# A last layer moved to whole numbers in bf16, its scales, roundings and bias moved to other engines

## The chip, the cores and the metric

One core of one Trainium2 chip. Times are device microseconds (us) of one execution of the kernel; lower is better. The kernel works on its own core alone and shares nothing.

## The reference, cut to what matters

Four stages add to `x` (8 batches of 512 tokens of 256 numbers, f32): a pruned attention, an FFN with FP4 blocks, a linear attention with layer norms, and the last layer, which is what the change is about. Its scales are one number for each token and one for each output channel:

```
scale = clip(max(abs(x)), 1e-8) / 127
x_q = round(x / scale)
out = matmul(x_q, w_q.T) * x_scale * w_scale.T + bias
x = x + tanh(g_ffn[1]) * out
```

The numbers in `x_q` and `w_q` are whole, from -128 to 127.

## The kernel before, in words

Up to about 750 us the kernel projects and attends. The rest is the feed stage (function `feed`), in which the tokens run in 16 units of 256 tokens through a pipeline six turns deep: in turn i the engines work on units i to i-5 at once (`u0` to `u5`). A turn is one call of `turn(i)` on each engine, with an order written out by hand, and semaphores count units. Each engine takes its instructions in that order, so a wait holds up all behind it.

In turn i, TensorE (PE) turns unit i's normed tokens (L1502), makes the next unit's attention output (`first_product`, L1474 and L1481), the gate and up products (L1522), turns and multiplies the hidden numbers of unit i-1 (L1531, L1481), makes unit i-2's linear attention, and for unit `u4` = i-4 turns the rounded numbers `q8` (L1605) and makes the last layer's product: a bf16 row of biases (L1614) and four f32 matmuls, which the profile shows as eight, against the weights `w.w8` that hold the whole numbers times the channel scale and the gate. The weight load of each matmul is a record of its own (PEld).

VectorE (DVE) does in turn i, among others: the sum `r4` of unit i-4 and its statistics (L1886 to L1893), then for `u5` the largest number of each token (L1901), the scale `sc8` (L1903), its reciprocal `iv8` (L1905), the rounding (L1908, two instructions) and the scaled whole numbers `q8` (L1914, two), then `rb` (L1924), the refined roots (L1778 to L1786) and the FP4 blocks of the hidden numbers (`h_start`, L1857 on) and of the tokens (`x_start`, `x_round`, L1830 to L1837). `output` (L1879) adds the last product in PSUM to `r4` and follows `x_round`. It frees the PSUM bank `w_ps`, in which the next `first_product` starts.

ScalarE (ACT) empties PSUM: the eight gate and up parts (`leave`, L1659), the turned tiles (L1646, L1670, L1694, L1725), and norms with Identity (L1624): `xn` at the start of a turn, `n4` (the last layer's input, L1700) after the magnitude L1637. GpSimd (POOL) has two powers a turn, `rs_a` and `rs_b` (L1467, L1470), and is else idle. Its loop takes `rs_a` of a turn and then `rs_b`:

```
for i in range(TURNS_A):
    e.wait_ge(s_ve_a, i + 1)
    e.tensor_tensor(rs_a ...)
    if i < TURNS_B:
        e.wait_ge(s_ve_b, i + 1)
        e.tensor_tensor(rs_b ...)
```

Before the first product, DVE splits two rows of biases into three bf16 parts each (`split_biases`, L1735 to L1752), and PE waits for them at `s_const`. After turn 15 no new unit comes in, and five turns more empty the pipeline.

Of the kernel before, what the change touches and what calls it, by code (L numbers as in the profile page):

```python
# [96 lines left out]
class Early:  # L97


    def __init__(self, m):  # L100
        self.wt = m.sb("wt", [P, 6, DC, D])
        self.wq1 = m.sb("wq1", [P, DC, D])
        self.cols = m.sb("cols", [P, 4, DC])
        self.bqw = m.sb("bqw", [P, DC, P])
        self.blk, self.ones = m.sb("blk", [P, P]), m.sb("ones", [P, P])
        self.x_in = m.two("x_in", [P, TT, D])
        self.c_in = m.two("c_in", [P, TT, D])
        self.s_x = [m.sem(f"x{p}") for p in range(2)]
        self.s_c = [m.sem(f"c{p}") for p in range(2)]

        self.s_evac, self.s_bias, self.s_bqw = m.sem("w_evac"), m.sem("bias_cols"), m.sem("bqw")
# [90 lines left out]
def prepare(m, a, w, ey, tiles, bank):  # L202
# [6 lines left out]
    s_gate, s_turned, s_order = m.sem("gate"), m.sem("w_turned"), m.sem("bias_order")  # L209
# [64 lines left out]
    def tensor(e):  # L274
        def turn(n):
            k = TURNS.index(n)
            e.wait_ge(s_w[n], 48 if n in (WK1, WV1) else 16)
            if k >= 4:
                e.wait_ge(ey.s_evac, k - 3)
            elif k == 3:  # L280
                e.wait_ge(ey.s_bias, 1)
            for oc in range(DC):
                for ic in range(DC):
                    ins = e.transpose(bank[k % 4][:, ic * D + oc * P:ic * D + oc * P + P],
                                      wn[:, n, oc, ic * P:ic * P + P], w.ident[:, :])
            ins.then_inc(s_turned, 1)

        def bias_columns():
            e.wait_ge(s_order, 1)
# [49 lines left out]
    def vector(e):  # L339
        dv = w.dve  # L340

        def bias_order():
            e.memset(ey.ones[:, :], 1.0).then_inc(ey.s_ones, 1)
            e.wait_ge(s_small, 64)
            for n in range(2):
                ins = e.tensor_copy(brow2[:, n].rearrange("a (c d h) -> a c h d", c=DC, d=DK),
                                    brow[:, n].rearrange("a (c h d) -> a c h d", c=DC, d=DK))
            ins.then_inc(s_order, 1)
# [6 lines left out]
        def bias_operand():  # L355
# [4 lines left out]
            ins.then_inc(ey.s_bqw, 1)  # L360
# [184 lines left out]
def project(m, a, w, ey, scr, bank, fp4):  # L545
# [126 lines left out]
    def tensor(e):  # L672
# [10 lines left out]
        def fill(s):  # L683
# [87 lines left out]
    def vector(e):  # L771
# [33 lines left out]
        def fill(s):  # L805
# [91 lines left out]
    def scalar(e):  # L897
# [19 lines left out]
        def fill(s):  # L917
# [423 lines left out]
def feed(m, a, out, w, scr, at):  # L1341
# [46 lines left out]
    rb, z, zg, n4, q8 = (m.sb(x, [P, N, D]) for x in ("rb3", "z3", "zg3", "n43", "q8"))  # L1388
    r4 = [m.sb(f"r4{n}", [P, N, D]) for n in range(3)]
    am8, iv8, sc8 = (m.sb(x, [P, N]) for x in ("am8", "iv8", "sc8"))  # L1390
    q8T = m.sb("q8T", [P, DC, U])
# [9 lines left out]
    s_set, s_const, s_dve = m.sem("feed_set"), m.sem("feed_const"), m.sem("feed_dve")  # L1401

# [53 lines left out]
    def gpsimd(e):  # L1456
        e.memset(ones16[:, :], 1.0).then_inc(s_set, 1)
        e.memset(bias16[:, :, :], 0.0).then_inc(s_set, 1)
        e.memset(half[:, :, :], -0.5).then_inc(s_set, 1)
# [3 lines left out]
        e.wait_ge(s_set, 6)  # L1463
# [8 lines left out]
    def tensor(e):  # L1472
        def bias_row(dst, n, first=False, last=False):
            return e.matmul(dst.rearrange("p (n d) -> p n d", n=N), ones16[:, :],  # L1474
                            bias16[:, n].unsqueeze(1).to_broadcast([65, N, D]), start=first, stop=last)
# [9 lines left out]
        def first_product(u):  # L1485
# [9 lines left out]
            bias_row(w_ps, 0, first=True)  # L1495
# [46 lines left out]
        def turn(i, opened=False):  # L1542
# [57 lines left out]
            if u4 is not None:  # L1600
                e.wait_ge(s_dve_q, u4 + 1)
# [3 lines left out]
                turned(tr[1], q8).then_inc(s_pe_q8T, 1)  # L1605
# [15 lines left out]
    def scalar(e):  # L1621
# [110 lines left out]
    def vector(e):  # L1732
        dv = Tally(s_dve)

        def split_biases():  # L1735
            bias = rows[0:65, BO:B8 + 1:B8 - BO]
# [12 lines left out]
            e.wait_ge(s_set, 6)  # L1749
# [39 lines left out]
        def variances_a(i):  # L1789
            e.wait_ge(s_set, 6)  # L1790
# [84 lines left out]
        def output(u):  # L1875
# [3 lines left out]
            e.tensor_tensor(flat(o_b[u % 2][:, :, :]), w_ps, flat(r4[u % 3][:, :, :]), ALU.add).then_inc(s_dve_out, 1)  # L1879

        def turn(i):
# [17 lines left out]
            if u5 is not None:  # L1899
# [3 lines left out]
                e.tensor_scalar(sc8[:, :], am8[:, :], 1e-8, 1.0 / 127.0, ALU.max, ALU.mult).then_inc(*dv.up())  # L1903
                e.wait_ge(*dv.now())
                e.reciprocal(iv8[:, :], sc8[:, :]).then_inc(*dv.up())  # L1905
                e.wait_ge(*dv.now())
# [44 lines left out]
        return (split_biases, first_sum, first_stats, variances_a, roots_a, variances_b, roots_b, x_start, x_round,  # L1951
# [8 lines left out]
def run(nc, whole, w, pr, fp4, pj, at, fd):  # L1960
# [6 lines left out]
    with ExitStack() as ctx:  # L1967
# [171 lines left out]
        def _(e):  # L2139
# [30 lines left out]
            (split_biases, first_sum, first_stats, variances_a, roots_a, variances_b, roots_b, x_start, x_round,  # L2170
             h_start, h_over, h_round, h_scaled, turn) = fd.vector(e)
            for z in range(at.last):
# [4 lines left out]
                if n == 5:  # L2177
                    split_biases()
# [55 lines left out]
```

## Time and profile before

| | us |
|---|---|
| median of 3 runs | 1261.91 (1260.28 to 1264.85) |
| the profiled execution, its own time | 1260.05 |
| its span, first to last instruction | 1258.3 |
| busy in the span: PE, DVE, ACT, POOL | 1036.8, 1041.8, 886.3, 120.2 |

Busy times are sums of records of one engine; the idle time of an engine that sets no end costs nothing. The mean granted TensorE clock was 0.974 of the full one. Start times in the rows count from the start of the span. "issue" is time for which the profile shows no wait.

### The profile page before, as it was taken

The page shows a single profiled execution, that of the slowest core. Times are in us where ns is not written, and L with a number is a line of the kernel's source. Part 1 is how long each engine was busy: PE and PEld are TensorE (multiplying, and loading weights), DVE is VectorE, ACT ScalarE, POOL GpSimd, SP SyncE. Part 2 cuts the span into 40 slices and gives each one's busy share as a digit, 9 for nine tenths or more (in the row PEclk, how much of TensorE's full clock was granted, in tenths as well). Part 3 has the DMA queues.
Part 4 walks back from the last instruction along what each step waited for, and adds up shares of the span by engine and source line. Part 5 has one row for each costly group of instructions (what it writes and reads, how often), then busy time and mean ns, then how long its engine had stood idle before and what let it go on. Part 6 is the DMA issues. An engine that isn't in the chain of part 4 may idle for free.

```text
span 1258.3 us, 17793 instructions
## 1 busy us (share of the span) xinstructions
PE 1036.8 (82%) x5688; PEld 504.5 (40%) x5688; DVE 1041.8 (83%) x2103; ACT 886.3 (70%) x1977; POOL 120.2 (10%) x128
## 2 busy tenths in 40 slices
PE   6869999967777767777777777898999999999985
PEld 4635566621111111111111112346667666766663
DVE  5987677788888888888888887347999999999965
ACT  5335566589999999999999996664555555554532
POOL 2161031110000000000000000001111111111111
PEclk9989999989999999999999999898999999999987
DMA  9713354042120222221113201010012111110000
GB/s 301 170 58 110 110 125 145 18 118 44 32 43 19 39 43 44 44 43 32 39 22 75 43 18 52 9 43 26 26 34 59 40 37 34 52 41 26 18 17 34
DMA packets 77888, 71.78 MB, mean 57 GB/s; under 512 B 13738, under 2 KB 71396, under 8 KB 77796
## 3 DMA queue, kind: packets, MB, share of 16 engines
q1 hardware_dynamic: 77796, 70.65, 21.4%
q8 instruction: 46, 0.75, 0.3%
q14 instruction: 46, 0.38, 0.1%
HBM read 42.83 MB, written 27.28 MB: 56 GB/s over the span
## 4 chain that ended last, share of the span: by engine, by line
PE 42%; ACT 35%; DVE 11%; issue 9%; SPq 1%; DMA 1%; POOL 0%; ACTq 0%; DVEq 0%
ACT ea L1301 18%; ACT prob L1315 15%; PE ps_a L1522 12%; PE ps_b L1481 6%; PE ps_c L1481 4%; PE ps_v L1481 2%; PE ps_a L1502 2%; DVE nmax L1202 2%; PE ps_a L1531 2%; PE ps_v L1174 1%; PE ps_c L1158 1%; PE ps_b L714 1%; PE ps_b L739 1%; PE ps_b L1125 1%; PE ps_b L1577 1%
## 5 line engine op out<-in xcount | busy, mean ns | idle before, releaser
L1301 ACT ACTIVATE ea<-ps_a,nmax 128x512 f32<-128x512 f32 x512 | 363.3, 750 | 85.1 <-DVE nmax L1202 85.1
L1202 DVE TENSOR_REDUCE nmax<-ps_a 128x2 f32<-128x1024 f32 x256 | 313.6, 1225 | 52.9 <-PE ps_a L1125 51.6
L1315 ACT ACTIVATE prob<-ps_b 128x1024 f32<-128x1024 f32 x214 | 236.7, 1106 | 0.0
L1125 PE MATMUL ps_b<-q_st,k_st 52*128 52x512 f16 x512 | 106.2, 391 | 138.7 <-ACT prob L1315 129.5
L1125 PEld LDWEIGHTS ps_b<-q_st,k_st 52*128 52x128 f16 x512 | 26.3, 93 | 364.9 <-ACT prob L1315 303.8
L1522 PE MATMUL ps_a<-wgu,xT 128*128 128x352 f32 x512 | 164.6, 466 | 2.6 <-ACT xT L1646 2.4
L1174 PE MATMUL ps_v<-prob,v_in 128*16 128x512 f32 x1024 | 135.1, 599 | 11.6 <-DVE att L1269 11.6
L1158 PE MATMUL ps_c<-ea,rz 128*32 128x512 f32 x1024 | 137.2, 608 | 0.0
L1301 ACT ACTIVATION_READ_ACCUMULATOR ea<-ps_a,nmax 128x1 f32 x512 | 137.0, 268 | 0.0
L1522 PEld LDWEIGHTS ps_a<-wgu,xT 128*128 128x128 f32 x512 | 94.5, 192 | 50.5 <-issue 5.3
L1659 ACT ACTIVATE ea<-ps_a 128x352 f32<-128x352 f32 x128 | 59.7, 466 | 76.8 <-PE ps_a L1522 76.8
L1125 PE MATMUL ps_a<-k_st,q_st 48*128 48x512 f16 x512 | 98.9, 382 | 2.0 <-ACT ea L1301 2.0
L1481 PE MATMUL ps_b<-wdn,hT 128*128 128x256 f32 (+1 forms) x384 | 97.1, 392 | 0.0
L1467 POOL TENSOR_TENSOR rs_a<-ve_a,half 128x4 f32<-128x4 f32 x20 | 20.2, 1012 | 657.5 <-DVE ve_a L1792 657.5
L1250 DVE MAX8 top<-rank 128x8 f32<-128x512 f32 x112 | 76.6, 684 | 0.2
L1256 DVE MATCH_REPLACE8 rank<-top,rank 128x512 f32<-128x512 f32 x112 | 75.7, 676 | 0.0
L1481 PEld LDWEIGHTS ps_b<-wdn,hT 128*128 128x128 f32 (+1 forms) x384 | 66.6, 189 | 21.9 <-issue 15.9
L1312 ACT ACTIVATE prob<-ps_b 128x512 f32<-128x512 f32 x84 | 45.6, 597 | 31.2 <-PE ps_b L1125 31.2
L1470 POOL TENSOR_TENSOR rs_b<-ve_b,half 128x4 f32<-128x4 f32 x19 | 38.9, 2045 | 260.7 <-DVE ve_b L1808 260.7
L1830 DVE SCALAR_TENSOR_TENSOR ea<-ea 128x512 f32<-128x512 f32 (+1 forms) x32 | 36.9, 1154 | 11.4 <-ACT ea L1641 6.7
L1174 PEld LDWEIGHTS ps_v<-prob,v_in 128*16 128x16 f32 x1024 | 17.5, 94 | 65.5 <-issue 61.6
L1158 PEld LDWEIGHTS ps_c<-ea,rz 128*32 128x32 f32 x1024 | 20.2, 108 | 50.5 <-issue 50.5
(275 smaller groups left out, 1660.9 us busy)
## 6 DMA issues: line engine op xcount, KB each, us to landing
k_scr<-k_p SPq DMA_DIRECT2D x24, 256.0 KB, 2.8
q_scr<-q_p SPq DMA_DIRECT2D x24, 256.0 KB, 2.6
q_st<-q_scr SPq DMA_DIRECT2D x32, 192.0 KB, 4.7
k_st<-k_scr SPq DMA_DIRECT2D x32, 192.0 KB, 5.0
c_in<-in_ctx SPq DMA_DIRECT2D x8, 512.0 KB, 4.3
x_in<-in_x SPq DMA_DIRECT2D x8, 512.0 KB, 4.6
v_scr<-v_s SPq DMA_DIRECT2D x8, 512.0 KB, 3.2
v_in<-v_scr SPq DMA_DIRECT2D x16, 256.0 KB, 3.2
```

The costliest lines, as they stand in the source:

```text
L1125: return e.matmul(bank, left[b][o:o + rows, r, t * P:t * P + P], right[b][o:o + rows, r], start=True, stop=True)
L1158: e.matmul(ps_c[32 * j:32 * j + 32, :], rz[:, n % TT, n // TT, j], ea[g % RING][:, j], start=(n == 0), stop=(n == GROUPS - 1)).then_inc(s_ ...
L1174: e.matmul(ps_v[32 * j:32 * j + DK, :], v_in[u % 2][:, t, o:o + DK], at.prob[g % RING][:, j], start=(t == 0), stop=(t == TT - 1)).then_inc ...
L1202: e.tensor_reduce(nmax[u % 2][:, t].rearrange("p (h r) -> p r h", h=2)[:, r], ps_a[:, z % 2 * 2:z % 2 * 2 + 2], AX_X, ALU.max, negate=True ...
L1250: e.max(top[:, :], rank[:, :]).then_inc(*dv.up())
L1256: e.match_replace(rank[:, :], top[:, :], rank[:, :], NEG).then_inc(*dv.up())
L1301: e.activation(ea[c % RING][:, g % 4], ps_a[:, g % 4], ACT.Exp, bias=nmax[u % 2][:, t, n:n + 1], accum_out=tot[u % 2][:, t, n:n + 1]).then ...
L1312: e.activation(dst[:, h], ps_b[:, h], ACT.Exp).then_inc(done, 1)
L1315: e.activation(dst, ps_b[:, :, :], ACT.Exp).then_inc(s_prob, 1)
L1481: ins = e.matmul(dst[:, t * D:t * D + D], left(c, t), right(c), start=False, stop=(last and t == N - 1 and c == chunks[-1]))
L1522: ins = e.matmul(gu[:, q % 2, 0:HALF_F], xT[:, c, t * P:t * P + P], w.wgu[:, c, k * HALF_F:(k + 1) * HALF_F], start=(c == 0), stop=(c == D ...
L1659: e.activation(dst[:, t, k % 2 * HALF_F:(k % 2 + 1) * HALF_F], gu[:, q % 2, 0:HALF_F], func).then_inc(s_act_gu, 1)
```

## The change

For the last layer: the token scale is left out of `q8`, which becomes whole numbers in bf16, and the weights, still f32 with their scale, are split once into three bf16 parts `w8_p` by GpSimd. PE turns `q8` with four bf16 matmuls against a bf16 identity, and makes the last product of twelve bf16 matmuls (two token halves, two chunks, three parts) with no bias row. ACT makes the two roundings, at the very start of its turn: two Identity instructions of 256 columns with scale `iv8` and bias 1.5*2^23, and one of 512 with bias minus that. DVE keeps the maximum, scale (now double-buffered) and reciprocal; its `output` becomes two scalar_tensor_tensor of 256 columns, product times token scale plus `r4`. GpSimd adds the bias to `r4`, one tensor_tensor of 128x512 f32 for each unit, in its loop between `rs_a` and `rs_b`, once `n4` has read `r4`. The one row of biases that is left to split is half as wide. Three semaphores of the preparation become one, with the same order of waits.

The diff, cut to its core:

```diff
     def gpsimd(e):
...
+        po = w.pool
+        e.tensor_copy(ident16[:, :], ident[:, :]).then_inc(*po.up())
+        e.wait_ge(w.s_w8, 1)
+        for n in range(3):
+            e.tensor_copy(w8_p[:, n], w.w8[:, :, :]).then_inc(*po.up())
+            e.wait_ge(*po.now())
+            if n < 2:
+                e.tensor_tensor(w.w8[:, :, :], w.w8[:, :, :], w8_p[:, n], ALU.subtract).then_inc(*po.up())
+                e.wait_ge(*po.now())
...
         for i in range(TURNS_A):
-            p = i % 2
+            p, u4 = i % 2, unit(i - 4)
             e.wait_ge(s_ve_a, i + 1)
             e.tensor_tensor(rs_a[p][:, :, :], ve_a[p][:, :, :], half[:, :, :], ALU.pow).then_inc(s_rs_a, 1)
+            if u4 is not None:
+                e.wait_ge(s_act_n4, u4 + 1)
+                e.tensor_tensor(r4[u4 % 3][:, :, :], r4[u4 % 3][:, :, :],
+                                rows[:, B8].unsqueeze(1).to_broadcast([P, N, D]), ALU.add).then_inc(s_pool_r4, 1)
             if i < TURNS_B:
                 e.wait_ge(s_ve_b, i + 1)
                 e.tensor_tensor(rs_b[p][:, :, :], ve_b[p][:, :, :], half[:, :, :], ALU.pow).then_inc(s_rs_b, 1)
...
     def tensor(e):
             if u4 is not None:
-                e.wait_ge(s_dve_q, u4 + 1)
+                if u4 == 0:
+                    e.wait_ge(s_set, 8)
+                e.wait_ge(s_act_q, 2 * u4 + 2)
                 if u1 is not None:
                     e.wait_ge(s_act_hT, 3 * u1 + 2)
                 e.wait_ge(s_act_q8T, u4)
-                turned(tr[1], q8).then_inc(s_pe_q8T, 1)
+                for c in range(DC):
+                    for t in range(N):
+                        ins = e.matmul(tr[1][:, c * U + t * P:c * U + t * P + P], q8[:, t, c * P:c * P + P],
+                                       ident16[:, :], start=True, stop=True)
+                ins.then_inc(s_pe_q8T, 1)
...
-                bias_row(w_ps, 1, first=True)
                 e.wait_ge(s_act_q8T, u4 + 1)
-                products(w_ps, lambda c, t: q8T[:, c, t * P:t * P + P], lambda c: w.w8[:, c],
-                         range(DC)).then_inc(s_pe_last, 1)
+                for t in range(N):
+                    for c in range(DC):
+                        for n in range(3):
+                            ins = e.matmul(w_ps[:, t * D:t * D + D], q8T[:, c, t * P:t * P + P], w8_p[:, n, c],
+                                           start=(c == 0 and n == 0), stop=(c == DC - 1 and n == 2))
+                ins.then_inc(s_pe_last, 1)
...
     def scalar(e):
         def turn(i):
+            if u5 is not None:
+                e.wait_ge(s_dve_q, u5 + 1)
+                for t in range(N):
+                    ins = e.activation(n4[:, t], n4[:, t], ACT.Identity, scale=iv8[:, t:t + 1], bias=to_whole[:, 0:1])
+                ins.then_inc(s_act_q, 1)
+                e.wait_ge(s_act_q, 2 * u5 + 1)
+                e.wait_ge(s_pe_q8T, u5)
+
+                e.activation(q8[:, :, :], n4[:, :, :], ACT.Identity, bias=to_whole[:, 1:2]).then_inc(s_act_q, 1)
             if u0 is not None:
                 x_normal(u0)
...
             if u4 is not None:
                 e.wait_ge(s_nb_a, i + 1)
-                e.wait_ge(s_dve_q, u4)
+                e.wait_ge(s_act_q, 2 * u4)
                 normal(n4, r4[u4 % 3], rs_a[p], nb_a[p], 1).then_inc(s_act_n4, 1)
...
     def vector(e):
-        def split_biases():
-            bias = rows[0:65, BO:B8 + 1:B8 - BO]
+        def split_bias():
+            bias = rows[0:65, BO]
...
-            e.tensor_tensor(flat(o_b[u % 2][:, :, :]), w_ps, flat(r4[u % 3][:, :, :]), ALU.add).then_inc(s_dve_out, 1)
+            e.wait_ge(s_pool_r4, u + 1)
+            for t in range(N):
+                ins = e.scalar_tensor_tensor(out=o_b[u % 2][:, t], in0=w_ps[:, t * D:t * D + D],
+                                             scalar=sc8[u % 2][:, t:t + 1], in1=r4[u % 3][:, t], op0=ALU.mult,
+                                             op1=ALU.add)
+            ins.then_inc(s_dve_out, 1)
...
-                e.reciprocal(iv8[:, :], sc8[:, :]).then_inc(*dv.up())
-                e.wait_ge(*dv.now())
-                for t in range(N):
-                    e.tensor_scalar(n4[:, t], n4[:, t], iv8[:, t:t + 1], ROUND, ALU.mult, ALU.add).then_inc(*dv.up())
                 e.wait_ge(*dv.now())
                 if u5:
-                    e.wait_ge(s_pe_q8T, u5)
-
-                for t in range(N):
-                    ins = e.tensor_scalar(q8[:, t], n4[:, t], ROUND, sc8[:, t:t + 1], ALU.subtract, ALU.mult)
-                ins.then_inc(s_dve_q, 1)
+                    e.wait_ge(s_act_q, 2 * u5 - 1)
+                e.reciprocal(iv8[:, :], sc8[u5 % 2][:, :]).then_inc(s_dve_q, 1)
```

## Rows read from the trace of the kernel before

**Rows 1.** Stretches: us, then busy us (x) of PE, PEld, DVE, ACT, POOL; PEclk, DMA, GB/s

```profile
927.98:1182.93 254.95, 251.01 (x1091) 179.13 (x1089) 240.27 (x510) 133.43 (x290) 33.29 (x20) 1.00 0.13 38
```

**Rows 2.** Timeline of PE in one steady turn: start us, us, instruction, [idle before <-releaser]

```profile
1074.36 0.60 PE L1502 MATMUL ps_a<-ident,q 128*128 128x128 f32 x4
...
1078.93 0.39 PE L1474 MATMUL ps_c<-bias,ones 65*128 65x512 bf16 x1
1079.16 1.89 PE L1481 MATMUL ps_c<-w,q8T 128*128 128x256 f32 x8
1080.89 0.60 PE L1502 MATMUL ps_a<-ident,xg 128*128 128x128 f32 x4
1081.88 0.38 PE L1474 MATMUL ps_c<-bias,ones 65*128 65x512 bf16 x1 [0.40 <-issue]
```

**Rows 3.** Timeline of DVE, the same turn

```profile
1068.00 0.17 DVE L1905 RECIPROCAL iv<-sc 128x2 f32<-128x2 f32 x1
...
1069.38 0.68 DVE L1924 TENSOR_TENSOR rb<-ps_b,rows 128x512 f32<-128x512 f32 x1
...
1070.84 1.62 DVE L1857 TENSOR_TENSOR ea<-ea 128x1408 f32<-128x1408 f32 x1
...
1078.41 0.69 DVE L1830 SCALAR_TENSOR_TENSOR ea<-ea 128x512 f32<-128x512 f32 x1
...
1079.86 0.69 DVE L1837 TENSOR_TENSOR xg<-xg,xs 128x512 f32<-128x512 f32 x1
1081.09 0.69 DVE L1879 TENSOR_TENSOR o_b<-ps_c,r 128x512 f32<-128x512 f32 x1 [0.54 <-PE ps_c L1481]
```

**Rows 4.** Timeline of ACT, the same turn

```profile
1068.92 0.47 ACT L1659 ACTIVATE ea<-ps_a 128x352 f32<-128x352 f32 x1 [0.29 <-PE ps_a L1522]
1070.96 1.09 ACT L1624 ACTIVATE xn<-r,nb_a,rs_a 128x256 f32<-128x256 f32 x2 [1.58 <-DVE nb_a L1786]
...
1077.53 1.07 ACT L1624 ACTIVATE n<-r,nb_a,rs_a 128x256 f32<-128x256 f32 x2
```

**Rows 5.** Timelines of POOL and DVE; for L479 its line view (ns min/median/max)

```profile
57.93 1.53 POOL L479 TENSOR_TENSOR gn<-gn,fs 128x384 f32<-128x384 f32 x1
...
54.62 0.56 DVE L461 TENSOR_SCALAR fm<-gn 128x768 uint32<-128x768 uint32 x1
...
58.80 1.08 DVE L461 TENSOR_SCALAR fm<-gn 128x768 uint32<-128x768 uint32 x1
...
L479 POOL TENSOR_TENSOR gn<-gn,fs x8: 839/1038/1882, 57.9 to 79.8; 128x384 f32<-128x384 f32 x8
...
1057.50 2.32 POOL L1470 TENSOR_TENSOR rs_b<-ve_b,half 128x4 f32<-128x4 f32 x1 [14.75 <-DVE ve_b L1808]
```

**Rows 6.** Timeline of DVE, two scalar_tensor_tensor with a PSUM operand

```profile
76.28 0.84 DVE L833 SCALAR_TENSOR_TENSOR x<-rows,c,ps_v 128x256 f32<-128x256 f32 x2
```

**Rows 7.** Timeline of turn 4's start, PE

```profile
902.80 0.66 PE L1502 MATMUL ps_a<-ident,xg 128*128 128x128 f32 x4 [0.63 <-DVE xg L1837]
```

**Rows 8.** The chain of waits, the first of eight bias-splitting steps, and what follows the last

```profile
755.26 0.34 DVE ea L1739
...
758.91 0.39 PE ps_c L1474
```

**Rows 9.** Timeline of all engines, the last 20 us

```profile
1238.20 1.01 POOL L1470 TENSOR_TENSOR rs_b<-ve_b,half 128x4 f32<-128x4 f32 x1 [3.89 <-DVE ve_b L1808]
1238.43 1.08 ACT L1624 ACTIVATE n<-r,nb_a,rs_a 128x256 f32<-128x256 f32 x2
...
1244.81 0.17 DVE L1905 RECIPROCAL iv<-sc 128x2 f32<-128x2 f32 x1
...
1246.33 1.12 PE L1502 MATMUL ps_a<-ident,q 128*128 128x128 f32 x4 [5.75 <-DVE q L1914]
...
1248.13 3.73 PE L1481 MATMUL ps_c<-w,q8T 128*128 128x256 f32 x8 [0.26 <-ACT q8T L1694]
...
1252.98 1.99 PE L1481 MATMUL ps_c<-w,q8T 128*128 128x256 f32 x8
```

More of the change, by code:

```diff
@@ L109, in __init__ @@
         self.s_c = [m.sem(f"c{p}") for p in range(2)]
-        self.s_evac, self.s_bias, self.s_bqw = m.sem("w_evac"), m.sem("bias_cols"), m.sem("bqw")
+        self.s_evac, self.s_bias = m.sem("w_evac"), m.sem("bias")
         self.s_rows, self.s_rows2 = m.sem("rows"), m.sem("rows2")
@@ L288, in bias_columns @@
         def bias_columns():
-            e.wait_ge(s_order, 1)
+            e.wait_ge(ey.s_bias, 1)
             for n in range(2):
@@ L1387, in feed @@
     sq = m.sb("sq3", [P, N, D])
-    rb, z, zg, n4, q8 = (m.sb(x, [P, N, D]) for x in ("rb3", "z3", "zg3", "n43", "q8"))
+    rb, z, zg, n4 = (m.sb(x, [P, N, D]) for x in ("rb3", "z3", "zg3", "n43"))
+    q8 = m.sb("q8", [P, N, D], BF16)
     r4 = [m.sb(f"r4{n}", [P, N, D]) for n in range(3)]
-    am8, iv8, sc8 = (m.sb(x, [P, N]) for x in ("am8", "iv8", "sc8"))
-    q8T = m.sb("q8T", [P, DC, U])
+    am8, iv8 = (m.sb(x, [P, N]) for x in ("am8", "iv8"))
+    sc8 = m.two("sc8", [P, N])
+    q8T = m.sb("q8T", [P, DC, U], BF16)
     o_b = m.two("o_b", [P, N, D])
@@ L1457, in gpsimd @@
         e.memset(ones16[:, :], 1.0).then_inc(s_set, 1)
-        e.memset(bias16[:, :, :], 0.0).then_inc(s_set, 1)
-        e.memset(half[:, :, :], -0.5).then_inc(s_set, 1)
+        e.memset(bias16[:, :], 0.0).then_inc(s_set, 1)
         e.memset(mv_a[:, :, :, :], 1.0).then_inc(s_set, 1)
@@ L1462, in gpsimd @@
         e.memset(mv_b[:, :, :, 1], 1.0).then_inc(s_set, 1)
-        e.wait_ge(s_set, 6)
+        for n, x in enumerate((ROUND, -ROUND)):
+            e.memset(to_whole[:, n:n + 1], x).then_inc(s_set, 1)
+        e.wait_ge(s_set, 7)
+        po = w.pool
[7 more added lines that the diff above has]
+                e.wait_ge(*po.now())
+        e.memset(half[:, :, :], -0.5).then_inc(s_set, 1)
+        e.wait_ge(s_set, 8)
         for i in range(TURNS_A):
-            p = i % 2
+            p, u4 = i % 2, unit(i - 4)
             e.wait_ge(s_ve_a, i + 1)
             e.tensor_tensor(rs_a[p][:, :, :], ve_a[p][:, :, :], half[:, :, :], ALU.pow).then_inc(s_rs_a, 1)
+            if u4 is not None:
+                e.wait_ge(s_act_n4, u4 + 1)
+                e.tensor_tensor(r4[u4 % 3][:, :, :], r4[u4 % 3][:, :, :],
+                                rows[:, B8].unsqueeze(1).to_broadcast([P, N, D]), ALU.add).then_inc(s_pool_r4, 1)
             if i < TURNS_B:
@@ L1472, in tensor, with bias_row @@
     def tensor(e):
-        def bias_row(dst, n, first=False, last=False):
+        def bias_row(dst):
             return e.matmul(dst.rearrange("p (n d) -> p n d", n=N), ones16[:, :],
-                            bias16[:, n].unsqueeze(1).to_broadcast([65, N, D]), start=first, stop=last)
+                            bias16[:, :].unsqueeze(1).to_broadcast([65, N, D]), start=True, stop=False)
         def products(dst, left, right, chunks, last=True):
@@ L1494, in first_product @@
             e.wait_ge(s_ldx[p], 48 * (u // 2 + 1))
-            bias_row(w_ps, 0, first=True)
+            bias_row(w_ps)
             products(w_ps, lambda c, t: att[p][:, c, t * P:t * P + P], lambda c: w.wo[:, c],
@@ L1748, in split_biases @@
             e.wait_ge(*dv.now())
-            e.wait_ge(s_set, 6)
+            e.wait_ge(s_set, 7)
             for n in range(3):
@@ L1902, in turn @@
                 e.wait_ge(*dv.now())
[L1903 to L1908 removed]
+                if u5 >= 2:
+                    e.wait_ge(s_dve_out, u5 - 1)
+                e.tensor_scalar(sc8[u5 % 2][:, :], am8[:, :], 1e-8, 1.0 / 127.0, ALU.max, ALU.mult).then_inc(*dv.up())
                 e.wait_ge(*dv.now())
                 if u5:
[L1911 to L1915 removed]
+                    e.wait_ge(s_act_q, 2 * u5 - 1)
+                e.reciprocal(iv8[:, :], sc8[u5 % 2][:, :]).then_inc(s_dve_q, 1)
                 if i > UNITS:
@@ L1949, in turn @@
                 first_stats(i + 1)
-        return (split_biases, first_sum, first_stats, variances_a, roots_a, variances_b, roots_b, x_start, x_round,
+        return (split_bias, first_sum, first_stats, variances_a, roots_a, variances_b, roots_b, x_start, x_round,
                 h_start, h_over, h_round, h_scaled, turn)
@@ L2169, in _ @@
                     scale_w8()
-            (split_biases, first_sum, first_stats, variances_a, roots_a, variances_b, roots_b, x_start, x_round,
+            (split_bias, first_sum, first_stats, variances_a, roots_a, variances_b, roots_b, x_start, x_round,
              h_start, h_over, h_round, h_scaled, turn) = fd.vector(e)
@@ L2177, in _ @@
                 if n == 5:
-                    split_biases()
+                    split_bias()
                 if n == 8:
```

26 lines of the change are left out of this document (15 added, 11 removed).

## The prediction

> **What bounds the kernel now.** I read the stretches first, since the change lies almost wholly in the feed stage. From the fifth to the fifteenth turn of TensorE (PE) ten turns take 254.95 us, 25.50 each, in which PE is busy for 251.01 and VectorE (DVE) for 240.27 [rows 1]. ScalarE (ACT) has 133.43, half, and GpSimd (POOL) 33.29. So two engines are nearly full, and taking work from one is worth no more than the distance to the other. Next the timelines of one steady turn, for the instruction at which either waits. DVE waits once, 0.54 us, for PE's last product, then runs `output` (L1879); PE waits 0.40 for that output, as it frees the bank [rows 2, 3]. A turn is thus one loop: last product, output, first product of the next turn, all of PE's work. DVE finishes `x_round` at 1080.55, before PE comes for it at 1080.89. PE ends last, with DVE some 0.4 us ahead of it. The first and the last record of the turn are rows; DVE's other instructions follow one another with nothing but small gaps.
>
> **PE's loop after the change.** Removed: the bias row, 0.23 start to start (1078.93 to 1079.16), and eight f32 records of 256 columns, 1.73 start to start (1079.16 to 1080.89) [rows 2]. Those are 0.216 each. The bias row shows that bf16 passes 512 columns in the time that f32 takes for one record of 256, so 256 bf16 columns cost 0.108 and twelve cost 1.30. That saves 0.43, and 0.23 with the row. The four turned tiles of `q8`, 0.60 with the latency of the last, 0.43 by columns (four of half of 0.216), become four of 128 bf16 columns: 0.22 by columns, and no more than 0.43 if their weight loads set the pace. I take 0.24, a saving of 0.20, since all else in bf16 here goes by columns. Together 0.86. But `output` grows: two scalar_tensor_tensor with a PSUM operand took 0.84 [rows 6] against 0.69 [rows 3], and both PE and DVE wait through it: +0.15. PE's loop becomes 25.50 - 0.86 + 0.15 = 24.79; bounds 24.6 (output no longer than now) and 25.0 (turned tiles no cheaper).
>
> **DVE's loop.** Between the reciprocal at 1068.00 and `rb` at 1069.38 lie the four tensor_scalar; with them gone `rb` starts some 0.1 after the reciprocal: -1.29 [rows 3]. Output +0.15. New is POOL's add of the bias to `r4`. It waits for `n4`, which ends at 1078.60 [rows 4], while DVE is in L1830, with two SBUF operands [rows 3]. Two more such, L1833 and L1837, are due before `x_round` is over. The early stage shows what that means: POOL's L479 of 384 columns held up an L461 of DVE, 1.08 us instead of 0.56, so 0.52 lost, though the POOL instruction takes 0.84 alone. And the tiny `rs_b` took 2.32 instead of 1.01 next to a long DVE instruction, ending 0.87 after that one: it got in between two of them [rows 5]. So the add will get in after L1830 and hold up L1833. Its length: 0.84 (shortest) to 1.04 (median) for 384 columns is 1.12 to 1.38 for 512; I take 1.2, and what DVE loses is 0.32 shorter, as above: 0.9. Bounds are 0, if they don't meet, and 1.9, the longest L479 in the trace. DVE's loop, now 25.50 less its wait of 0.54, 24.96, becomes 24.96 - 1.29 + 0.15 + 0.9 = 24.72. PE stays the bound by a hair: **24.8 us a turn, 0.7 less, 7.0 over ten turns**.
> The Trainium skill (SBUF — State Buffer, "Who interferes with whom") says that a DVE instruction with two SBUF inputs and a GpSimd one that reads SBUF exclude each other, whoever is first holding the ports for the whole instruction. The trace agrees on the exclusion, by the 1.08 above; held for the whole 1.2 it would make the DVE loop 25.0.
>
> **The new work on ACT** is 1.07 us for two instructions of 256 columns [rows 4] and some 0.65 for one of 512, an estimate below those two; beside it ACT is busy for 13.3 of 25.5 us [rows 1]. It stands first in its turn, right where ACT now sits idle for 1.58 before `xn` [rows 4]. `leave` ends at 1069.39, roundings and `q8` would end near 1071.2, `xn` near 1072.3 instead of 1072.05, and DVE reads it only behind L1857 and another instruction of that length, after 1073; PE wants `q8` at 1074.36 [rows 2]. Nothing waits. Less slack is left at `h_start` (L1857): DVE will come for the gates at 1070.84 - 1.14 = 1069.70, ACT gives them at 1069.39 + 0.15 = 1069.54. Costs nothing, just.
>
> **The turns at the edges.** In turn 4 the add is there while the roundings aren't yet, and there PE waits 0.63 for DVE's L1837 [rows 7]: +0.9. Turn 5's start comes 0.86 earlier, the output not being in that loop yet. The biases: eight steps from 755.26 to 758.91, on the chain that ended last [rows 8]; with half the columns I take 1.1 of the 3.65 off (bounds 0, if another engine is right behind, and 1.8). POOL's splitting of the weights, five instructions of 512 columns near 267 us, meets a DVE of that stage with slack: +0.2 (0 to 1). The semaphores that are merged keep their order: 0, as they are covered by the same DVE order; no queue of SP is touched.
>
> **The tail.** POOL takes its work in order. In turn 18 `rs_b` starts at 1238.20 and is on the path to the end; now the add stands ahead of it and waits for `n4`, whose end is 1239.51 [rows 9]. So `rs_b` starts at 1239.55 + 1.2 = 1240.75: **+2.5 us, a new wait**. Behind it is DVE's root, then `z`, then all of the end. The steady turns don't have it: `n4` ends at 1078.60 and the next `rs_b` starts 25.50 after 1057.50, at 1083.0 [rows 4, 5]. Turns 15 and 16 are still PE's: -0.2 for the turned tiles each, +0.15 for one output: -0.25. From the reciprocal's end at 1244.98 to the end: rounding and `q8` on ACT 1.8 instead of 1.3; turned tiles 0.7 instead of 1.12, at half the clock (512 columns at 1.2 GHz and the 0.27 that the row has beyond its columns): even. Then `n4` and the maximum as before, roundings again +0.5; turned -0.2 or even; the last products. PE's clock is at its lower level for 3.73 of products at 1248.13 and at its upper one for 1.99 at 1252.98 [rows 9], after 5.5 us of work; the new kernel gives it less. At the upper level twelve bf16 take 1.5, at the lower 2.8. The end comes between 0.2 earlier and 1.4 later; I take +0.6. Tail: 2.5 - 0.25 + 0.6 = +2.9.
>
> **Sum:** -7.0 + 0.9 - 0.86 - 1.1 + 0.2 + 2.9 = -4.9 (rounded). The profiled execution took 1260.05, its span plus 1.75, so 1255.1 of that kind; against the median, 1261.91, 1.9 higher, it is **1257.0**. A difference of 0.3%, 3.8 us, is about what a measurement of this kernel can tell.
>
> **Rivals.**
> *The lock costs all that DVE won.* If POOL holds DVE for its whole 1.2, DVE's loop is 25.02, 0.5 less a turn: -4.8 + 1.2 - 0.86 - 1.1 + 0.2 + 2.9 = -2.5, 1259.4, within 0.3%. Against: the 0.52 for 0.84, and nothing in the rows for it. The Trainium skill's rule (SBUF — State Buffer, same section) speaks for this case. A wait of DVE at `h_start` would come to the same. With a cold clock at the end as well, 1260. Chance 0.30, with mixtures around.
> *The lock costs more: slower.* If the add takes 1.9, as the longest L479 did, or is met by DVE twice, the loop is 25.73, +0.2 a turn: 2.3 + 1.9 - 0.2 - 1.1 + 0.2 + 2.9 = +6.0, 1268. The place is L1833 of each turn. It decides once DVE loses over 1.7 us per add. For: three DVE instructions with two SBUF operands in a row. Against: after L1837 come PSUM readers. Chance 0.12.
> *The bf16 product isn't cheaper.* A weight load's record is 0.16 on the mean, 179.13 over 1089 [rows 1]; twelve of them, all exposed, would add 2.0 a turn: 26.8 instead of 25.50, 13 + 0.9 + 1.1 - 1.1 + 0.2 + 2.9, 1279. Against: with PE busy for 251 of 255 us, today's loads are hidden. Chance 0.02.
>
> **Numbers.** Forecast 0.56, nearly all of it over 0.3% faster; same 0.34; slower 0.13 with the spread of the medians. The range takes in 24.6 a turn below and the first rival with a cold end above, and 1.5 for the medians on either side: 1253.0 to 1262.5. The other two lie outside.
>
> **What would show it.** Ten turns in 248 us, PE busy over 98% of them; L1833's form of 512 columns 0.9 longer than 0.69; the start of `rs_b` in turn 18 set by POOL's add and not by `ve_b`; the first product near 757.8. Wrong if DVE no longer waits for the last product at `output`, if ACT's rounding sits in PE's path in steady turns, or if twelve bf16 records take over 1.5 us start to start.

## The result, and the profile after

The changed kernel takes 1256.88 us (median; 1253.83 to 1263.56) against 1261.88 (1259.77 to 1265.2) of the kernel before beside it: ratio 0.9966, 95% interval 0.995 to 0.9982, 5.0 us less where 4.9 were forecast. A second comparison gave 1257.43 and 0.9971 (0.9955 to 0.9987). The profiled execution took 1260.15, one of the longer ones, and hardly differs from that of before, 1260.05; so its total says nothing and it has to be read by stretches. The marks are the starts of the turned `xg` on PE (`x_T`), one a turn:

```
stretch                                before    after     difference   forecast
start to turn 0                        781.08    783.11    +2.03        -0.9
turn 0 to turn 3                        98.40     98.58    +0.18         0
turn 3 to turn 4                        23.32     24.27    +0.95        +0.9
turn 4 to turn 5                        25.02     24.26    -0.76        -0.86
turn 5 to turn 15                      255.11    249.23    -5.88        -7.0
turn 15 to the end of the span          75.37     78.95    +3.58        +2.9
```

Stretches of the changed kernel, ten turns (us, busy us of PE, PEld, DVE, ACT, POOL, then clock, DMA share, GB/s):

```profile
906.83:1155.92 249.09, 245.31 (x1121) 172.07 (x1121) 238.88 (x479) 149.70 (x321) 48.87 (x30) 1.00 0.13 40
```

It answers to [rows 1]. A turn is 24.9 instead of 25.5. PE has 5.7 us less, ACT 16 more, and DVE only 1.4 less though four of its instructions a turn are gone: POOL's adds and the longer `output` have taken most of that back. The timeline of one steady turn, all engines, shows where:

```profile
1067.58 0.17 DVE L1956 RECIPROCAL iv<-sc 128x2 f32<-128x2 f32 x1
1067.66 0.69 DVE L1965 TENSOR_TENSOR rb<-ps_b,rows 128x512 f32<-128x512 f32 x1
...
1068.85 1.08 ACT L1715 ACTIVATE n<-n,to_whole,iv 128x256 f32<-128x256 f32 x2
...
1069.96 0.72 ACT L1720 ACTIVATE q<-n,to_whole 128x512 bf16<-128x512 f32 x1
...
1073.93 0.39 PE L1633 MATMUL ps_a<-ident,q 128*128 128x128 bf16 x4
1074.15 4.26 PE L1505 MATMUL ps_b<-wdn,hT 128*128 128x256 f32 x16
...
1076.70 0.68 DVE L1872 SCALAR_TENSOR_TENSOR ea<-ea 128x512 f32<-128x512 f32 x1
1076.97 1.54 POOL L1490 TENSOR_TENSOR r<-r,rows 128x512 f32<-128x512 f32 x1 [9.13 <-ACT n L1657]
1077.41 1.64 DVE L1875 SCALAR_TENSOR_TENSOR xg<-ea 128x512 f32<-128x512 f32 x1
1078.35 1.48 PE L1648 MATMUL ps_c<-w_p,q8T 128*128 128x256 bf16 x12
1079.09 0.69 DVE L1879 TENSOR_TENSOR xg<-xg,xs 128x512 f32<-128x512 f32 x1
1079.84 0.66 PE L1526 MATMUL ps_a<-ident,xg 128*128 128x128 f32 x4
1079.87 0.87 DVE L1923 SCALAR_TENSOR_TENSOR o_b<-ps_c,sc,r 128x256 f32<-128x256 f32 x2
1080.84 0.38 PE L1498 MATMUL ps_c<-bias,ones 65*128 65x512 bf16 x1 [0.35 <-issue]
```

`rb` starts 0.08 after the reciprocal, where four roundings stood between them [rows 3]. The second of the two rounding instructions of `x_round` (L1875, L1833 before) takes 1.64 instead of 0.69, since POOL's add got in behind L1872. `output` has no record of a wait any more: DVE is done with `xg` at 1079.78 and PE's product ends at 1079.83, so the two engines arrive within 0.05 of each other. ("DVE no longer waits" was one of my signs of being wrong. Taken by the record it has come true; but `output` starts 1.52 behind the product's start, as it does in the run placed below, where its wait is on record.) The roundings on ACT are over at 1070.68, and PE takes `q8` at 1073.93 without a wait.

The start of turn 4 on PE, to be held against [rows 7]:

```profile
905.96 0.66 PE L1526 MATMUL ps_a<-ident,xg 128*128 128x128 f32 x4 [1.58 <-DVE xg L1879]
```

The last 25 us, to be held against [rows 9]:

```profile
1233.91 1.09 ACT L1657 ACTIVATE n<-r,nb_a,rs_a 128x256 f32<-128x256 f32 x2
...
1235.08 1.26 POOL L1490 TENSOR_TENSOR r<-r,rows 128x512 f32<-128x512 f32 x1 [5.15 <-ACT n L1657]
1236.30 1.02 POOL L1494 TENSOR_TENSOR rs_b<-ve_b,half 128x4 f32<-128x4 f32 x1
...
1242.91 0.17 DVE L1956 RECIPROCAL iv<-sc 128x2 f32<-128x2 f32 x1
...
1246.40 2.72 PE L1648 MATMUL ps_c<-w_p,q8T 128*128 128x256 bf16 x12 [0.78 <-ACT q8T L1736]
1247.31 1.26 POOL L1490 TENSOR_TENSOR r<-r,rows 128x512 f32<-128x512 f32 x1 [4.13 <-ACT n L1657]
1247.99 0.61 DVE L1952 TENSOR_SCALAR sc<-am 128x2 f32<-128x2 f32 x1
...
1252.12 2.72 PE L1648 MATMUL ps_c<-w_p,q8T 128*128 128x256 bf16 x12 [0.78 <-ACT q8T L1736]
```

`rs_b` of turn 18 follows the add without a gap, and the add follows `n4`: the new wait. Two things I had not forecast stand below it: the scale (L1952, two numbers a row) takes 0.61 instead of 0.17 beside the next add, and both of the last products run at 2.72, where twelve such records take 1.48 in the steady turns; before, only the first of the two was at the lower level.

The +2.03 ahead of turn 0 goes with PE's clock: granted 0.83 of full speed between 760 and 780 us, against 1.00 in the trace of before. From PE's first bias row to turn 0 the trace of before takes 22.17 us, this one 25.07, and the second profile of the changed kernel, with 0.98 granted there, 22.18; in it turn 0 is at 779.82, 1.3 earlier than before.

### The profile page after: what moved, and what is told of

Its sections match the earlier page's. It is cut to its first block, busy times and chain, and to the rows that moved or that the text cites. A ratio compares the mean times of both kernels' runs of the same rounds, so it can differ in the third digit from the quotient of the medians.

```text
span 1258.4 us, 17946 instructions
## 1 busy us (share of the span) xinstructions
PE 1032.9 (82%) x5736; PEld 495.1 (39%) x5736; DVE 1036.3 (82%) x2055; ACT 912.3 (72%) x2025; POOL 148.3 (12%) x152
## 4 chain that ended last, share of the span: by engine, by line
PE 39%; ACT 36%; DVE 13%; issue 10%; SPq 1%; DMA 1%; POOL 0%; DVEq 0%; ACTq 0%
ACT ea L1301 18%; ACT prob L1315 15%; PE ps_a L1546 11%; PE ps_b L1505 6%; PE ps_c L1505 2%; PE ps_v L1505 2%; DVE nmax L1202 2%; PE ps_v L1174 1%; PE ps_a L1526 1%; PE ps_a L1555 1%; PE ps_c L1648 1%; PE ps_b L1125 1%; PE ps_c L1158 1%; PE ps_b L714 1%; PE ps_b L739 1%
## 5 line engine op out<-in xcount | busy, mean ns | idle before, releaser
L1872 DVE SCALAR_TENSOR_TENSOR ea<-ea 128x512 f32<-128x512 f32 (+1 forms) x32 | 36.9, 1154 | 10.6 <-ACT ea L1674 5.9
```

## The experiments

My theory: each of the places at which POOL's add meets something costs what the traces show (0.95 in DVE's loop, 0.9 in turn 4, 2.5 and 0.44 in the tail), the steady turn is set by PE and DVE alike, within 0.1 of each other, and the bf16 product is what makes PE faster. The rivals say that DVE still sets the turn, that other waits stand right behind those named, or that the gain has another source. "Turn" is the period of the starts above in turns 6 to 14; "tail" is turn 15 to the end of the span.

### Without the add, and with fewer parts

no_add leaves out the addition of the layer's bias to `r4`, and `output`'s wait for it:

```
-            if u4 is not None:
-                e.wait_ge(s_act_n4, u4 + 1)
-                e.tensor_tensor(r4[u4 % 3][:, :, :], r4[u4 % 3][:, :, :],
-                                rows[:, B8].unsqueeze(1).to_broadcast([P, N, D]), ALU.add).then_inc(s_pool_r4, 1)
...
-            e.wait_ge(s_pool_r4, u + 1)
```

two_parts leaves the third part of the weights out of the product, and no_add_two leaves out both:

```
-                        for n in range(3):
+                        for n in range(2):
...
-                                           start=(c == 0 and n == 0), stop=(c == DC - 1 and n == 2))
+                                           start=(c == 0 and n == 0), stop=(c == DC - 1 and n == 1))
```

> Leaves out the add of the last layer's bias on GpSimd, and the waits for it. Theory A: in the changed kernel PE's loop and DVE's loop are equal within 0.1 us (24.90 a turn), DVE's through 0.95 us lost in the xg instruction while GpSimd's add holds it. Then a steady turn falls only to 24.80-24.86, xg is back from 1.64 to 0.69, and DVE waits 0.8 us for the last product. Rival B: DVE alone sets the turn; then 23.95. Rival C: PE alone; then 24.90 exactly. In the tail all agree: turn 18's rs_b starts 2.5 us earlier, right after ve_b; the scale of the last unit takes 0.17 instead of 0.61.

> The last product from two of the three bf16 parts, eight matmuls instead of twelve (leaves out the third part of the weights). PE's loop is 0.47 us shorter (four of 0.118). Theory A: the turn stays at 24.84-24.90, as DVE's loop holds it, and PE waits 0.4 longer for x_round. Rival B: the same. Rival C (PE alone): 24.43.

> Both edits at once: no bias add, and two of the three parts (leaves out both). Theory A: now PE's loop of 24.35-24.45 sets the turn, 0.5 less than with either edit alone. Rival B: 23.95. Rival C: 24.43, but then two_parts alone has given that too.

Beside 1260.51 of the kernel before: no_add 1251.51 (ratio 0.9938, 0.9917 to 0.996), two_parts 1256.25 (0.9961, 0.994 to 0.9982), no_add_two 1251.72 (0.9914, 0.9881 to 0.9947). Their turns are 24.90, 24.74 and 24.47. PE in a steady turn of no_add:

```profile
1074.02 1.48 PE L1644 MATMUL ps_c<-w_p,q8T 128*128 128x256 bf16 x12
1075.34 0.60 PE L1522 MATMUL ps_a<-ident,xg 128*128 128x128 f32 x4
1076.52 0.38 PE L1494 MATMUL ps_c<-bias,ones 65*128 65x512 bf16 x1 [0.58 <-issue]
```

and of two_parts:

```profile
1075.78 1.05 PE L1648 MATMUL ps_c<-w_p,q8T 128*128 128x256 bf16 x8
1077.28 0.65 PE L1526 MATMUL ps_a<-ident,xg 128*128 128x128 f32 x4 [0.45 <-DVE xg L1879]
```

These two tell the loops apart. Without the add DVE's `xg` is ready early, PE's `x_T` starts 1.32 after the product, and the turn is still 24.90: PE alone sets it. I was wrong to expect 24.80 to 24.86 for this run; rival C had the 24.90. With the add but four records fewer, PE waits 0.45 for DVE and the turn is 24.74: that is DVE's loop. Here no expectation was met, neither my 24.84 to 24.90 nor rival C's 24.43: the two loops lie further apart than my 0.1, and nearer than C had them. In the changed kernel the first is the longer by 0.16, and the 0.95 that DVE loses costs nothing there. With neither, 24.47 is PE's loop less 0.43 (I had expected 24.35 to 24.45). What leaving out the add brings comes from outside the steady turns: turn 4's period is 23.32 again, and the tail is 75.0 instead of 78.95.

### The width of the bias splitting

The question is what the narrower splitting is worth, and whether it brings on the lower clock behind it. In wide_split, and again in wide_again, the columns of both biases are split and one is used:

```
-            bias = rows[0:65, BO]
+            bias = rows[0:65, BO:B8 + 1:B8 - BO]
```

In pool_split GpSimd takes the same steps behind its splitting of the weights, near 272 us, and VectorE none:

```
+            e.tensor_copy(b_part[:, n], left).then_inc(*po.up())
...
+                e.tensor_tensor(b_rem[:, n], left, b_part[:, n], ALU.subtract).then_inc(*po.up())
...
-                if n == 5:
-                    split_bias()
```

> Only the splitting of the biases is as wide as before (two rows, one of them not used). Theory: the eight steps take 3.65 us again instead of about 2.8, and the first product starts 0.8 us later; whether the end is later by that depends on PE's clock in the 100 us behind it, which I expect to vary from run to run by more. Rival: the narrower split itself brings on the lower clock near 765 us; then this kernel has the full clock there, as the kernel before, and reaches the first full turn 2 us or more earlier.

> The wide split again, timed against the changed kernel of the same job. Theory: only the chain's 0.8 us are lost, 0.5 to 1.5 over the changed kernel. Rival, after the first look (1261.8 against 1256.9): the delay of the first product moves PE's clock as well, and 3 us or more are lost.

> GpSimd splits the bias near 272 us, and VectorE has no splitting at all at 752 us. Theory: the first product comes 2.8 us earlier against the attention's last instructions, unless another wait stands right behind; the end moves by 1.5 to 3 us. Rival (another wait ends last once the split is gone, or the clock eats it): less than 1 us.

wide_split gave 1261.8 (0.9996, 0.9979 to 1.0012). Its profile has the lower clock too (0.80 granted between 760 and 780 us), so the narrower splitting is not what brings that on. It was run again with twelve executions beside twelve of the changed kernel. There wide_again has a median of 1260.29 and 0.9985 (0.9973 to 0.9997), the changed kernel 1257.43 and 0.9971, and pool_split 1257.38 and 0.9969 (0.9955 to 0.9983). So moving the rest away brings nothing. Width costs 1.8 us by the ratios and 2.9 by the medians, with intervals that overlap: the chain's 0.8 fits in, and whether more is lost by the clock, as the rival says, stays open. The chain of waits says what the path gains. In wide_again (start us, us, what):

```profile
755.12 0.34 DVE ea L1781
...
758.43 0.29 DVE bias L1793
...
758.77 0.50 PE ps_c L1498
```

and in the changed kernel:

```profile
755.28 1.09 ACT prob L1312 x2
...
756.42 0.39 PE ps_b L1125
756.80 0.98 PE ps_v L1174 x8
757.79 0.32 PE ps_b L1125 x2
758.11 0.32 PE ps_c L1498
```

DVE's eight steps now end at 757.89, and the chain doesn't pass through them any more: it comes by ACT's exponentials and PE's own records of the attention, ready 0.2 later. So of the 1.1 us that DVE saves, PE's first bias row gains 0.87 (758.04 against 758.91 [rows 8]), and taking the steps away altogether can't bring more.

### The order on GpSimd

In rsb_first the three lines of `rs_b` stand ahead of the add in each turn:

```
+            if i < TURNS_B:
+                e.wait_ge(s_ve_b, i + 1)
+                e.tensor_tensor(rs_b[p][:, :, :], ve_b[p][:, :, :], half[:, :, :], ALU.pow).then_inc(s_rs_b, 1)
             if u4 is not None:
                 e.wait_ge(s_act_n4, u4 + 1)
```

> GpSimd's loop takes rs_b first and the bias add behind it. In the tail rs_b of turn 18 follows ve_b at once: -2.5 us. In the steady turns the add now meets the small root instructions and the 1408-column ones instead of xg: xg is back to 0.69, some other DVE instruction is 0.95 longer; nb_b comes later, and with it z and the third gate part that stands behind z on ACT. If that has slack, the turn stays at 24.90 and turn 4 keeps about 0.9: 2.5 to 3.5 us less in all. If it has none: 24.9 plus up to 0.9 a turn, and the whole is slower by up to 6 us.

1258.74 (0.9984, 0.9972 to 0.9995), where the changed kernel had 0.9971: no gain, where I had expected 2.5 to 3.5 us, though the add is out of the way of L1875 (0.69) and turn 4's period is 23.32. The tail has grown from 78.9 to 81.3. POOL and DVE in turn 16:

```profile
1199.54 2.32 POOL L1490 TENSOR_TENSOR rs_b<-ve_b,half 128x4 f32<-128x4 f32 x1 [12.37 <-DVE ve_b L1850]
1201.83 1.94 POOL L1493 TENSOR_TENSOR r<-r,rows 128x512 f32<-128x512 f32 x1
...
1202.57 1.22 DVE L1820 TENSOR_TENSOR tm<-rs_b 128x4 f32<-128x4 f32 x1
```

The reader of `rs_b`, four numbers a row, comes right behind it and takes 1.22 instead of 0.16, because it now meets the add. So it does in the steady turns, which stay at 24.90 all the same, and in turns 15, 16 and 17; in turn 18 the second instruction behind it is the one held:

```profile
1234.45 1.12 DVE L1824 TENSOR_SCALAR tm<-tm 128x4 f32<-128x4 f32 x1
```

In the drained turns DVE's root is on the path. Measured from turn 15's start, `rs_b` of turns 16, 17 and 18 comes 0.8, 2.3 and 3.3 later than in no_add, and the fourth hold, 0.95, lies behind. Four times about 1 is more than what was won: `rs_b` of turn 18 is 58.18 behind turn 15's start, against 56.85 in the changed kernel. The wait that I had moved away from one root had come back at its readers.

So the add was put one turn later, where a reduction runs beside it, the last unit's behind the loop; placed_two is that kernel without the third part of the weights in the product:

```
-            if u4 is not None:
-                e.wait_ge(s_act_n4, u4 + 1)
-                e.tensor_tensor(r4[u4 % 3][:, :, :], r4[u4 % 3][:, :, :],
+            u5 = unit(i - 5)
+            if u5 is not None:
+                if unit(i - 1) is not None:
+                    e.wait_ge(s_dve_hid, i)
+                e.wait_ge(s_act_n4, u5 + 1)
+                e.tensor_tensor(r4[u5 % 3][:, :, :], r4[u5 % 3][:, :, :],
...
+        e.wait_ge(s_dve_q, UNITS)
+        e.tensor_tensor(r4[(UNITS - 1) % 3][:, :, :], r4[(UNITS - 1) % 3][:, :, :],
...
```

> The changed kernel with GpSimd's add of the bias moved one turn back in GpSimd's order: it stands behind rs_a of the next turn, waits for VectorE's last long gate instruction (so that it falls beside the maximum, which reads one tensor only), and the last unit's add waits for the reciprocal. My theory: the GELU instruction loses nothing (0.69 instead of 1.64), the scale behind the maximum is held by 0.44 instead, as it was in the last turn of the changed kernel; VectorE's loop 24.3; PE's own work keeps the turn at 24.90; turn 4's period back from 24.27 to 23.3 (-0.9); rs_b of turn 18 2.5 earlier; the scale of the last unit 0.17 instead of 0.61 (-0.4). Together -3.8 against the changed kernel: 1253.6. Rival (other waits stand right behind, as with the bias split): the three do not add up and the time is 1255 to 1257.

> The kernel of the run placed, and the last product with two of the three weight parts (the third, the lowest bits of the weights, is left out). My theory: PE's loop is 24.90 - 0.43 = 24.47 and VectorE's, 24.3, is below it, so the turn is 24.47, -4.3 over ten turns against placed: 1249.3. Without the placing, two parts alone gave 24.74, as VectorE set the turn. Rival: the scale is held for longer than 0.44, or the add meets the next instruction too; then VectorE sets the turn at 24.6 to 24.75 and the time is 1251 to 1252.5.

placed: 1251.29 (1250.39 to 1251.9) against 1262.11 of before beside it, ratio 0.9915 (0.99 to 0.993). It computes all that the changed kernel does and beats both. A steady turn, GpSimd, VectorE and PE:

```profile
1066.58 1.62 DVE L1866 TENSOR_REDUCE hs<-ea 128x88 f32<-128x1408 f32 x1
...
1066.62 1.28 POOL L1493 TENSOR_TENSOR r<-r,rows 128x512 f32<-128x512 f32 x1 [2.99 <-DVE ea L1905]
...
1069.72 0.39 PE L1639 MATMUL ps_a<-ident,q 128*128 128x128 bf16 x4
...
1073.23 0.69 DVE L1881 SCALAR_TENSOR_TENSOR xg<-ea 128x512 f32<-128x512 f32 x1
...
1074.14 1.48 PE L1654 MATMUL ps_c<-w_p,q8T 128*128 128x256 bf16 x12
1075.46 0.60 PE L1532 MATMUL ps_a<-ident,xg 128*128 128x128 f32 x4
1075.66 0.88 DVE L1929 SCALAR_TENSOR_TENSOR o_b<-ps_c,sc,r 128x256 f32<-128x256 f32 x2 [1.01 <-PE ps_c L1654]
...
1076.63 0.38 PE L1504 MATMUL ps_c<-bias,ones 65*128 65x512 bf16 x1 [0.58 <-issue]
```

The wait for the gate product (L1905) puts the add beside the TENSOR_REDUCE that takes the maximum of each block of hidden numbers (L1866), not beside the token maximum ahead of the scale, from which my 0.44 came. Neither is longer for it (1.28 and 1.62), DVE now waits 1.01 for PE, and no scale is held. L1881, the rounding step that my expectation calls the GELU instruction, takes 0.69 again. Turns are 24.90, turn 4's period 23.32, the tail 75.1: 0.95 and 3.9 less than in the changed kernel, 4.8 together. The rival, waits right behind, is refuted by that and by the median. The median is 2.3 below my 1253.6, and not all of that is the placing's: turns 0 to 3, ahead of the first add, take 96.44 in this profile against 98.58, and wide_again, with the add in its old place, has 96.43 there. The tail of placed:

```profile
1229.96 1.02 POOL L1497 TENSOR_TENSOR rs_b<-ve_b,half 128x4 f32<-128x4 f32 x1 [2.65 <-DVE ve_b L1856]
...
1240.07 2.72 PE L1654 MATMUL ps_c<-w_p,q8T 128*128 128x256 bf16 x12 [0.78 <-ACT q8T L1742]
...
1241.66 0.17 DVE L1958 TENSOR_SCALAR sc<-am 128x2 f32<-128x2 f32 x1
...
1245.14 1.47 PE L1654 MATMUL ps_c<-w_p,q8T 128*128 128x256 bf16 x12 [0.78 <-ACT q8T L1742]
```

`rs_b` is released by `ve_b`, the last scale takes 0.17, and the last product runs at the upper level again (1.47), which I had not counted on.

placed_two, with a part less in the product: 1248.69 (0.9899, 0.9882 to 0.9916), turns 24.47, as expected with DVE out of the way; with the add in its old place two parts had given 24.74. Removing work from PE pays in full only once DVE has been relieved.

### Which part makes PE faster

f32_product keeps whole numbers and scales at the exit, but `q8`, the turned tiles and the product are f32, and GpSimd doesn't split the weights:

```
-                        for n in range(3):
-                            ins = e.matmul(w_ps[:, t * D:t * D + D], q8T[:, c, t * P:t * P + P], w8_p[:, n, c],
-                                           start=(c == 0 and n == 0), stop=(c == DC - 1 and n == 2))
+                        ins = e.matmul(w_ps[:, t * D:t * D + D], q8T[:, c, t * P:t * P + P], w.w8[:, c],
+                                       start=(c == 0), stop=(c == DC - 1))
```

dve_round keeps bf16 and gives both roundings back to VectorE, in halves:

```
+                for t in range(N):
+                    e.tensor_scalar(n4[:, t], n4[:, t], iv8[:, t:t + 1], ROUND, ALU.mult, ALU.add).then_inc(*dv.up())
+                e.wait_ge(*dv.now())
...
+                for t in range(N):
+                    ins = e.tensor_scalar(q8[:, t], n4[:, t], ROUND, None, ALU.subtract)
```

> The changed kernel with q8, its turned form and the last product in f32 as before (eight records of 256 columns instead of twelve in bf16; no splitting of the weights on GpSimd); whole numbers, scale at the exit, roundings on ScalarE and the add on GpSimd stay. My theory: PE's loop grows by what bf16 saved, 0.31 for the product (1.73 against 1.42) and 0.21 for the turned tiles (0.43 against 0.22): 24.90 + 0.52 = 25.42 a turn, +5.2 over ten turns, and nearly 1 in the tail: 1263. Rival (twelve bf16 records save nothing of worth, the bias row and VectorE's relief are the gain): 24.9 to 25.0 a turn, 1257 to 1258.

> The changed kernel with both roundings back on VectorE (four instructions on halves), q8 still whole numbers in bf16. My theory: VectorE's loop 24.74 + 1.29 = 26.03 sets the turn: +1.13 a turn, +11.3 over ten turns, and some 1.5 less in the tail, where VectorE's rounding is the shorter: 1267. Rival (ScalarE's part was not needed, PE's saving is the gain): 24.9 a turn and 1256 to 1257.

f32_product took 1265.68 (1.0026, 1.0008 to 1.0044), turns 25.57. PE, one steady turn:

```profile
1077.68 0.60 PE L1520 MATMUL ps_a<-ident,q 128*128 128x128 f32 x4
...
1082.25 1.99 PE L1637 MATMUL ps_c<-w,q8T 128*128 128x256 f32 x8
1084.08 0.60 PE L1520 MATMUL ps_a<-ident,xg 128*128 128x128 f32 x4
1085.26 0.38 PE L1492 MATMUL ps_c<-bias,ones 65*128 65x512 bf16 x1 [0.58 <-issue]
```

From the turned tiles to the product 4.57, as before, where placed has 4.42; product to `x_T` 1.83 against 1.32: together 0.66, where I had expected 0.52. In f32, then, the rearrangement is worth nothing in the steady turns: the bias row is gone, but eight f32 records take 1.83 instead of the 1.73 that they took behind it, and `output` has grown by 0.18. Each turn is 0.06 longer than before the change. All of PE's gain is bf16's.

dve_round took 1269.87 (1.0061, 1.0043 to 1.0079), turns 25.93 (expected 26.03), with PE waiting for DVE's `xg` in each:

```profile
1083.98 0.66 PE L1526 MATMUL ps_a<-ident,xg 128*128 128x128 f32 x4 [1.21 <-DVE xg L1870]
```

Without ACT's part the bf16 product would have been a loss of 8 us. I was off by 3 us on its total: turns 15 and 16 are DVE's too, 1.9 more from turn 15 to the last scale but one, and what VectorE's quicker rounding gives back behind it is 0.9.

## Why the prediction was right, and where it was not

**PE's loop**, forecast at 24.79, is 24.90. The product with its bias row: 0.64 less from start to start (1.32 in placed, where nothing waits, against 1.96), taken as 0.66; twelve records at 0.110. `output`: +0.18 (1.17 from `x_T` to the next bias row against 0.99), taken as 0.15. From the turned tiles to the product: 4.42 against 4.57, 0.15 less, taken as 0.20: the tiles gave 0.22 (0.22 against 0.44 start to start), but the sixteen f32 records behind them take 4.20 instead of 4.13. The three sum to -0.61, where I had -0.71. The saving was put too high by 0.1 a turn, 1.1 us over ten: this is a size.

**DVE's loop**, forecast at 24.72, is 24.74 by two_parts. Roundings gone: -1.30 (taken 1.29). Lost to the add: 0.95 (taken 0.9), in the instruction named. PE the bound by a hair: confirmed, by no_add. The row from which I took the hold was of another form, though: L461 is a tensor_scalar with one operand in SBUF. That an instruction with two is held in the same way was shown only by this run.

**The first rival**, that the lock costs the whole 1.2 and the turn is 25.02, fell by that 0.95. The hold itself does last to the add's end: the add ends at 1078.51, and L1875, 0.69 long by itself, 0.54 later. The runs also show whom the add holds: tensor_tensor and scalar_tensor_tensor with two operands in SBUF, and tensor_scalar too, with one (L1952, L1824); TENSOR_REDUCE never (L1866, L1948). The Trainium skill (SBUF — State Buffer, "Who interferes with whom") draws the same line: tensor_scalar can enter the mode that takes the port shared with GpSimd, tensor_reduce on trn2 can't. The second rival and the third fell with the turns of 24.90.

**ACT's new work** cost nothing in the steady turns: the roundings started at 1068.85, right behind the last `leave`, and PE took `q8` without a wait.

**Turns 4 and 5**: +0.95 and -0.76, taken as +0.9 and -0.86. placed gives the first back.

**Biases**: I took 1.1; DVE's steps are 1.1 shorter, the path 0.87, as another way to the same matmul stands 0.2 behind. The lower bound had named that case. **The weights on POOL**, taken as 0.2: no cost is seen. DVE is busy for 34.68 us between 260 and 300 us against 34.70, and its first step of the bias splitting, near 755 us, comes 0.08 later in one profile of the changed kernel and 0.32 earlier in the other.

**The tail** is +3.58, taken as 2.9, and here the terms were off more than their sum. The wait of `rs_b` behind `ve_b` is 2.5, as forecast, and it is gone in placed. From turn 15 to that `rs_b` all the rest is -0.92 (56.85 against 55.27, less 2.5), taken as -0.25. In placed it is -0.42 (54.85). Of the 0.5 between the two, 0.3 is PE's clock, which in turn 17 of the changed kernel rises some instructions sooner (four turned tiles at 1212.24 take 0.72, at 1208.07 in placed 1.03), and the rest is the mark, which in the changed kernel waits a little for DVE. From the reciprocal's start in turn 18 to the end: 15.49 against 13.49, +2.0, taken as +0.6 with 1.4 as its bound. The step that failed is the clock of the last product, which I had left between both levels: at 2.72 instead of 1.47 it is 1.25 of this, and the turned tiles ahead of it, 0.61 instead of 0.40, another 0.2. 0.44 is the held scale, which the prediction didn't have: I had looked for the add's neighbours in the steady turn only.

**The sum** came out right, 1257.0 against 1256.88, and that is luck by more than it looks. The second profile of the changed kernel lies 3.2 us below that of before, and the forecast less its two misses, 1.1 too much in the turns and 0.7 too little in the tail, is 3.1. The other 1.8 of the agreement stand in no term; the start alone differs by 3 us from one execution to the next. A difference of 3.2 would be 0.9975, inside both intervals. The holds, the waits and the engine that sets the turn are as forecast; the clock at the end and the held scale are not. (The three chances under "Numbers" add up to 1.03.)

## What to carry to other kernels

An operation moved to an idle engine is paid for at its neighbours: list for each place where it can fall, in the steady turns and in the first and last ones as well, what runs beside it on VectorE, and of which kind, and what stands behind it in its queue; here its place was worth 4.8 us by the traces, as much as the change itself. Where two engines' loops are within 0.2 of each other, cut both, or expect no more than the distance between them: one part of the weights less was worth 0.16 a turn alone and 0.43 with VectorE relieved. And when a wait is removed from a producer, look at once at its reader.

## What the runs showed of the hardware

- Small VectorE instructions are held too, to the end of GpSimd's add: two numbers a row (L1952) took 0.61 instead of 0.17, ending 0.03 after the add did, four numbers 1.22 instead of 0.16. And one of GpSimd's that meets VectorE gets longer itself: the add's record is 1.26 alone, 1.54 where it got in behind one VectorE instruction of 512 columns, 1.94 in rsb_first behind one of 1408. Beside a reduction it is 1.28.
- Twelve bf16 records of 256 columns follow one another at 0.110, half of the f32 ones' 0.216. The eight f32 records of the last product take 1.73 behind the bf16 bias row and 1.83 without it, and sixteen f32 records 0.07 more behind bf16 tiles than behind f32 ones. No run here tells why.
- In the drained turns PE's clock is at its lower level (1.2 GHz) for both last products of the changed kernel, 2.72 each. In placed the granted clock is 1.00 between 1244 and 1248 us, against 0.50 in the changed kernel, and the last product is back at the upper level, 1.47. There the two products start 5.07 apart instead of 5.72; 0.44 of this is the scale that is no longer held, and 0.2 the turned tiles ahead of the last product, already at the upper level. no_add (5.06) does as placed, rsb_first (5.72) and dve_round (5.52) as the changed kernel, and placed_two, with eight records a product, stays at the lower level with 5.28. That it was the closeness was not tried.
